# Another instruction order for the first thirteen attention units and what leads up to them

### Which function is being tuned?

```python
ln_out = _ln(hidden_states, ln_w, ln_b)
q = _fp8_linear_pertensor(ln_out, wq, wq_scale, q_in_scale)     # then _ln over each head of 128
k = _fp8_linear_pertensor(ln_out, wk, wk_scale, k_in_scale)     # then _ln
v = _fp8_linear_pertensor(ln_out, wv, wv_scale, v_in_scale)
core = _gqa(q, k, v)
qx = _fp8_linear_pertensor(ln_out, wqx, wqx_scale, qx_in_scale) # then _ln
kvx = jnp.einsum('bsi,oi->bso', cond, w_kv_x)                   # kx (then _ln) and vx
xout = _gqa(qx, kx, vx)
catq = _div_clamp_fp8(jnp.concatenate([core, xout], axis=-1), proj_smooth)
return jnp.einsum('bsi,oi->bso', catq, wproj) * (proj_in_scale * proj_w_scale)
```

### Which lines change?

Instructions of the first thirteen units, and of the preparation ahead of them, stand in another order in the lists of TensorE, ScalarE, VectorE and GpSimd. None is added or taken away, and the periodic part is as before. The diff, cut to the head of each list:

```diff
 (TensorE)
     do("ln", 1)
     do("p1", 0, 0, 1)
+    do("ln", 2)
     do("p1", 0, 1, 1)
     do("vx", 0)
     do("p1", 0, 2, 2)
-    do("ln", 2)
...
     do("ln", 3)
+    do("p1", 0, 4, 2)
+    do("p1", 0, 5, 2)
     do("p2", 0, 4)
     do("p2", 0, 0)
-    do("p1", 0, 4, 2)
     do("p2", 0, 1)
     do("p2", 0, 2)
+    do("scores", 0, 0)
     do("p2", 0, 3)
-    do("scores", 0, 0)
-    do("p1", 0, 5, 2)
     do("scores", 0, 1)
     do("p1", 0, 4, 0)
-    do("scores", 0, 2)
     do("p1", 0, 5, 0)
     do("p1", 0, 4, 1)
     do("p1", 0, 5, 1)
-    do("scores", 0, 3)
+    do("p1", 0, 6, 2)
+    do("scores", 0, 2)
     do("p2", 1, 4)
     do("turn", 0, 0)
+    do("p1", 0, 7, 2)
     do("p2", 1, 0)
     do("values", 0, 0)
+    do("scores", 0, 3)
...
 (ScalarE)
             load_w(0, 0)
+            load_w(0, 1)
             div(1)
-            load_w(0, 1)
             take_kx(0)
             take_p1(0, 0, 2)
-            load_p(0, 0)
-            load_p(0, 1)
             take_p1(0, 1, 2)
             load_w(0, 2)
             take_p1(0, 0, 0)
+            centre(1)
             load_w(0, 3)
-            centre(1)
+            div(2)
+            centre(2)
             take_p1(0, 1, 0)
-            div(2)
+            div(3)
             take_p1(0, 0, 1)
-            div(3)
-            centre(2)
             take_p1(0, 1, 1)
+            div(4)
             centre(3)
             take_p1(0, 2, 2)
-            div(4)
             take_p1(0, 3, 2)
-            load_p(0, 2)
+            take_vx(0)
+            take_p1(0, 2, 0)
+            load_p(0, 0)
+            take_p1(0, 3, 0)
             div(5)
-            take_p1(0, 2, 0)
-            take_p1(0, 3, 0)
+            take_p1(0, 3, 1)
             take_p1(0, 2, 1)
-            take_p1(0, 3, 1)
             norm_a()
-            take_vx(0)
+            load_p(0, 1)
+            take_p2(0, 0)
             take_p2(0, 4)
-            take_p2(0, 0)
             div(6)
...
 (VectorE)
-            go(ls, 3)
+            go(ls, 6)
+            go(q[0], 3)
+            go(lr)
             go(q[0], 2)
-            go(ls)
-            go(q[0])
-            go(ls, 2)
+            go(lr, 6)
+            go(q[1])
             go(lr)
-            go(q[0])
-            go(lr, 2)
-            go(q[0])
-            go(q[1], 2)
+            go(q[1])
+            go(lr)
+            go(q[1])
             go(lr)
             go(xs[0], 2)
...
+            go(c[1], 2)
+            go(c[0])
+            go(b[0], 2)
+            go(b[1])
+            go(r[0], 3)
             go(q[3])
-            go(r[0], 8)
+            go(r[0], 5)
+            go(q[4], 2)
+            go(b[2], 2)
+            go(a[2])
             go(q[4], 3)
...
 (GpSimd)
             norm_q(2, 0)
+            load_w(1, 4)
             norm_q(2, 1)
+            load_w(1, 5)
             norm_q(2, 2)
             norm_q(2, 3)
+            load_w(1, 0)
             norm_q(2, 4)
-            load_w(1, 4)
-            load_w(1, 5)
             norm_q(2, 5)
-            load_w(1, 0)
```

More of the change, by code:

```diff
@@ L131, in attention_order @@
     do("turn", 0, 2)
-    do("p1", 0, 6, 2)
+    do("scores", 0, 4)
     do("p2", 1, 2)
-    do("scores", 0, 4)
-    do("p1", 0, 7, 2)
     do("values", 0, 2)
     do("turn", 0, 3)
+    do("p2", 1, 3)
     do("scores", 1, 0)
+    do("values", 0, 3)
     do("scores", 1, 1)
-    do("p2", 1, 3)
+    do("p1", 0, 6, 0)
     do("scores", 1, 2)
-    do("values", 0, 3)
-    do("p1", 0, 6, 0)
     do("turn", 0, 4)
@@ L146, in attention_order @@
     do("p2", 2, 4)
-    do("scores", 1, 3)
     do("p1", 0, 6, 1)
     do("values", 0, 4)
-    do("project", 0, 0)
+    do("scores", 1, 3)
     do("turn", 1, 0)
     do("p1", 0, 7, 1)
+    do("scores", 1, 4)
     do("p2", 2, 0)
+    do("project", 0, 0)
     do("values", 1, 0)
     do("turn", 1, 1)
-    do("scores", 1, 4)
+    do("scores", 2, 0)
+    do("scores", 2, 1)
     do("p2", 2, 1)
-    do("project", 0, 1)
     do("values", 1, 1)
-    do("scores", 2, 0)
     do("turn", 1, 2)
     do("p1", 1, 0, 2)
+    do("p1", 1, 1, 2)
     do("p2", 2, 2)
-    do("scores", 2, 1)
-    do("p1", 1, 1, 2)
     do("values", 1, 2)
@@ L168, in attention_order @@
     do("p2", 2, 3)
+    do("project", 0, 1)
     do("values", 1, 3)
+    do("scores", 2, 2)
     do("p1", 1, 0, 0)
-    do("scores", 2, 2)
+    do("turn", 1, 4)
     do("p1", 1, 1, 0)
-    do("turn", 1, 4)
+    do("p1", 1, 0, 1)
     do("project", 0, 2)
+    do("p1", 1, 1, 1)
     do("project", 0, 3)
@@ L177, in attention_order @@
     do("values", 1, 4)
-    do("p1", 1, 0, 1)
     do("turn", 2, 0)
-    do("p1", 1, 1, 1)
     do("p2", 3, 0)
@@ L1660, in scalar @@
             take_p1(0, 0, 0)
+            centre(1)
             load_w(0, 3)
-            centre(1)
+            div(2)
+            centre(2)
             take_p1(0, 1, 0)
-            div(2)
+            div(3)
             take_p1(0, 0, 1)
-            div(3)
-            centre(2)
             take_p1(0, 1, 1)
+            div(4)
             centre(3)
             take_p1(0, 2, 2)
-            div(4)
             take_p1(0, 3, 2)
-            load_p(0, 2)
+            take_vx(0)
+            take_p1(0, 2, 0)
+            load_p(0, 0)
+            take_p1(0, 3, 0)
             div(5)
-            take_p1(0, 2, 0)
-            take_p1(0, 3, 0)
+            take_p1(0, 3, 1)
             take_p1(0, 2, 1)
-            take_p1(0, 3, 1)
             norm_a()
-            take_vx(0)
+            load_p(0, 1)
+            take_p2(0, 0)
             take_p2(0, 4)
-            take_p2(0, 0)
             div(6)
+            take_p1(0, 4, 2)
+            take_p1(0, 5, 2)
+            take_p2(0, 2)
+            take_p1(0, 4, 0)
+            take_p1(0, 5, 0)
+            exps(0, 0)
+            take_p1(0, 4, 1)
+            take_p1(0, 5, 1)
             take_p2(0, 1)
[L1685 to L1688, removed]
+            div(7)
+            take_p2(0, 3)
+            take_turn(0, 0)
             exps(0, 1)
[L1690 to L1694, removed]
+            take_p2(1, 4)
             exps(0, 2)
-            take_turn(0, 0)
-            take_p2(1, 4)
             take_p2(1, 0)
-            exps(0, 3)
             take_values(0, 0)
@@ L1704, in scalar @@
             take_turn(0, 2)
-            div(7)
+            take_values(0, 1)
+            exps(0, 3)
+            load_w(1, 4)
             take_p2(1, 2)
-            take_values(0, 1)
-            load_p(0, 3)
-            load_w(1, 4)
-            load_w(1, 5)
             take_values(0, 2)
+            take_turn(0, 3)
+            take_p1(0, 7, 2)
             exps(0, 4)
-            take_turn(0, 3)
+            take_p1(0, 6, 2)
             exps(1, 0)
-            take_p1(0, 7, 2)
-            take_p1(0, 6, 2)
             take_p2(1, 3)
             take_values(0, 3)
+            take_p1(0, 6, 0)
+            load_w(1, 5)
             exps(1, 1)
-            take_p1(0, 6, 0)
             take_turn(0, 4)
             load_w(1, 0)
+            take_p1(0, 7, 0)
             exps(1, 2)
             take_p2(2, 4)
-            take_p1(0, 7, 0)
+            take_p1(0, 6, 1)
             take_values(0, 4)
             take_turn(1, 0)
+            load_p(0, 2)
+            exps(1, 3)
+            load_p(0, 3)
             take_p1(0, 7, 1)
+            take_p2(2, 0)
+            load_w(1, 1)
             take_values(1, 0)
-            take_p1(0, 6, 1)
-            take_p2(2, 0)
-            exps(1, 3)
             take_turn(1, 1)
+            exps(1, 4)
             take_p2(2, 1)
-            load_w(1, 1)
             take_values(1, 1)
+            take_turn(1, 2)
             load_w(1, 2)
+            exps(2, 0)
             take_p2(2, 2)
-            take_turn(1, 2)
             load_w(1, 3)
+            take_turn(1, 3)
             take_values(1, 2)
-            take_turn(1, 3)
+            take_p1(1, 1, 2)
             take_p1(1, 0, 2)
-            exps(1, 4)
-            exps(2, 0)
-            take_p1(1, 1, 2)
             take_p1(1, 0, 0)
-            take_p2(2, 3)
             take_values(1, 3)
             take_p1(1, 1, 0)
+            take_p2(2, 3)
+            exps(2, 1)
             take_turn(1, 4)
-            exps(2, 1)
             take_p2(3, 4)
@@ L1755, in scalar @@
             take_turn(2, 0)
-            take_p1(1, 1, 1)
             take_p2(3, 0)
@@ L1759, in scalar @@
             exps(2, 2)
+            take_p1(1, 1, 1)
             for g in range(2):
@@ L2627, in vector @@
             go(lr)
-            go(xs[0], 2)
             go(q[1])
             go(lr)
-            go(q[1])
             go(xs[0])
             go(q[1])
+            go(lr)
             go(xs[0])
-            go(lr, 4)
+            go(lr)
+            go(a[0])
+            go(lr)
+            go(xs[0], 2)
+            go(lr)
+            go(a[1])
+            go(lr)
             go(xs[0])
[L2637 to L2640, removed]
+            go(a[1])
             go(lr, 2)
@@ L2643, in vector @@
             go(xs[0])
-            go(a[0])
+            go(b[0])
```

(133 more changed lines are left out.)

### What does the profiler show before the change?

How to read it: one execution, slowest core, us unless ns; L and a number is a source line. 1 busy time by engine, 2 the same in 40 slices (tenths; PEclk the granted TensorE clock), 3 DMA queues, 4 the chain that set the end, 5 groups by cost and what they waited for, 6 DMA issues and landing times.

```text
span 809.8 us, 14424 instructions
## 1 busy us (share of the span) xinstructions
PE 775.2 (96%) x4848; PEld 669.7 (83%) x4848; DVE 638.8 (79%) x1509; ACT 536.8 (66%) x1236; POOL 490.3 (61%) x858
## 2 busy tenths in 40 slices
PE   3678999999999999999999999999999999999997
PEld 2567888898988899888988888998888777777787
DVE  6979999889998899898989794966754568886644
ACT  6889886899678996779675555533332267986332
POOL 2589878978798885988883876433310136627510
PEclk9889999999999999999999999999999999999999
DMA  7000120012100120000200323968422000001001
GB/s 251 13 1 1 46 73 1 2 40 75 45 1 2 53 92 14 2 2 0 72 27 14 132 67 88 253 167 296 128 66 78 14 1 14 27 1 40 1 1 53
DMA packets 29224, 45.59 MB, mean 56 GB/s; under 512 B 4128, under 2 KB 18272, under 8 KB 29024
## 3 DMA queue, kind: packets, MB, share of 16 engines
q1 hardware_dynamic: 27760, 41.31, 17.3%
q10 hardware_dynamic: 1392, 3.37, 1.2%
HBM read 43.49 MB, written 1.18 MB: 55 GB/s over the span
## 4 chain that ended last, share of the span: by engine, by line
PE 86%; DVE 5%; ACT 4%; DMA 2%; POOL 1%; issue 1%; ACTq 0%; SPq 0%; DVEq 0%
PE PS L1199 19%; PE PS L1059 10%; PE PS L1269 8%; PE PS L1154 7%; PE PS L1128 7%; PE PS L1090 7%; PE PS L1081 4%; PE PS L1111 3%; PE PS L1100 3%; PE PS L1383 3%; PE PS L1138 2%; PE PS L1335 2%; PE PS L1345 1%; DMA l_KM<-share 1%; PE PS L1351 1%; PE PS L1371 1%
## 5 line engine op out<-in xcount | busy, mean ns | idle before, releaser
L3659 POOL TENSOR_SCALAR raw<-raw,mvq,rsq 128x128 f32<-128x128 f32 x312 | 200.9, 657 | 1.6
L1199 PE MATMUL PS<-xq,WH 128*128 128x512 f32 x472 | 149.4, 398 | 0.0
L1199 PEld LDWEIGHTS PS<-xq,WH 128*128 128x128 f32 x472 | 86.3, 190 | 17.5 <-issue 1.9
L1059 PE MATMUL PS<-WH,xq 128*128 128x256 f32 (+1 forms) x256 | 90.3, 369 | 8.7 <-DVE xq L2339 4.4
L1199 PE MATMUL PS<-xq,WL 128*128 128x512 f32 x236 | 92.7, 393 | 0.0
L1059 PE MATMUL PS<-WL,xq 128*128 128x256 f32 (+1 forms) x256 | 83.9, 344 | 0.0
L2439 DVE BATCH_NORM_STATS2 st<-raw 128x6 f32<-128x128 f32 x320 | 74.3, 277 | 9.8 <-ACT raw L1520 6.9
L1269 PE MATMUL PS<-xq,m_hh 128*128 128x256 f32 x384 | 70.2, 283 | 1.3 <-DVE m_hl L3321 1.2
L1520 ACT ACTIVATE raw<-PS,sca 128x512 f32<-128x512 f32 (+1 forms) x96 | 59.7, 634 | 14.5 <-PE PS L1059 13.3
L1128 PE MATMUL PS<-PT,vr 128*128 128x256 f32 x256 | 66.6, 382 | 1.8 <-ACT kT L1537 1.4
L1090 PE MATMUL PS<-kT,qT 128*128 128x256 f32 x256 | 65.2, 381 | 0.7 <-ACT P L1548 0.7
(11 more groups left out here) (316 smaller groups left out, 2110.0 us busy)
## 6 DMA issues: line engine op xcount, KB each, us to landing
wst<-in_wgu SPq DMA_DIRECT2D x24, 256.0 KB, 2.8
wst<-in_wall SPq DMA_DIRECT2D x18, 256.0 KB, 3.1
l_KM<-share SPq DMA_DIRECT2D x9, 384.0 KB, 4.1
dst<-in_wdn SPq DMA_DIRECT2D x24, 128.0 KB, 2.8
wst<-in_wkvx SPq DMA_DIRECT2D x8, 256.0 KB, 3.2
m_pre<-in_wo ACTq DMA_DIRECT2D x1, 2048.0 KB, 9.6
l_KM<-share SPq DMA_DIRECT2D x6, 256.0 KB, 6.4
l_S<-share SPq DMA_DIRECT2D x6, 256.0 KB, 6.1
```

Source lines behind the costliest of these rows:

```text
L1059: t = e.matmul(PS[:, b, o:o + n], xq[s][:, k, c * 128:(c + 1) * 128], W[:, k, w0:w0 + n], start=(k == 0 and i == 0), stop=(k == 1 and i == 1))
L1199: t = e.matmul(PS[:, b, :], W[wi][:, gu, k, :], a[:, k, cols], start=(n == 0), stop=(n == 5))
L3659: t = e.tensor_scalar(v, v, mvq[:, par, n, 0:1], rsq[:, par, n:n + 1], ALU.add, ALU.mult)
```

### How fast was the old version?

| | before |
|---|---|
| time, median of 3 runs | 813.47 us (812.93 to 813.54) |
| the profiled execution: its own time | 811.64 us |
| the profiled execution: span of the trace | 809.8 us |
| PE / PEld busy in the span | 775.2 us (96%) / 669.7 us (83%) |
| DVE / ACT / POOL busy | 638.8 us (79%) / 536.8 us (66%) / 490.3 us (61%) |
| mean granted TensorE clock | 0.989 |
| chain that ended last | PE 86%, DVE 5%, ACT 4%, DMA 2%, POOL 1% |

### What happened to the run time?

New time over old: 0.9979, so close to no change.

| | before | after |
|---|---|---|
| time, median of 22 runs each, on the same chip | 813.36 us (811.74 to 815.84) | 812.05 us (810.07 to 813.71) |
| the profiled execution: its own time | 811.64 us | 810.07 us |
| span of the trace | 809.8 us | 808.2 us |
| PE busy | 775.2 us | 775.5 us |
| mean granted TensorE clock | 0.989 | 0.991 |

The ratio of after to before is 0.9979, with a 95% interval of 0.9971 to 0.9988: faster by 1.7 us (the medians differ by 1.3 us), where 4.0 us had been forecast. The time lies within the range of the prediction, and the forecast gain is more than twice the measured one.

The account below looks back on a forecast made before the run. The prediction took TensorE to bound the kernel from 50 us on. Its terms, 2.5 + 1 + 1 - 0.5 = 4.0 us of gain, gave 809.5 us, with a range of 805.5 to 814.0.

Parts of the forecast that it names:

- TensorE bounds everything behind the first units, and a shift there is carried to the end: From 50 us on TensorE is busy nearly all the time, so the 4.0 us saved before lasts to the end.
- 2.5 us from the hole of 3.79 us ahead of the first `p2` tile: TensorE's wait ending at 48.40: two projection tiles ahead of it and an earlier `vx` copy on ScalarE save 2.5 us.
- 1 us from the sooner row statistics: VectorE's row statistics before the first quantising bring the centring at 26.39 about 1.5 us sooner; 1 us counted.
- 1.0 us from the clock: With a shorter hole TensorE's granted clock of 0.79 in 50 to 60 us improves: 1.0 of at most 2.1 us.
- 0.5 us given back as waits for VectorE's normalising: VectorE is busy 9.81 of 10 us in 60 to 70, so waits for its normalising cost about 0.5 us.
- The strongest way to the other side: VectorE and ScalarE can't follow the denser head; waits cost 2 to 3 us more than saved: 816 us; slower 0.15.

Follow-up runs that it names:

- the tail: The new order only behind the first roots, put on the kernel before with its old order up to there: 814.36 us, ratio 1.0001 (0.9987 to 1.0016).

### Why the kernel got faster by less than half of what was forecast

The main cause of the gain is one move: ScalarE's copy of `vx` (2.4 us) no longer stands between the normalising of the first heads and the copies that the first `scores` tiles need, and no longer keeps the PSUM bank of the third `p2` tile. With this copy alone put back the changed kernel took 815.57 us, a ratio to before of 1.0018 (1.0007 to 1.0029) instead of 0.9979 (0.9971 to 0.9988). So in the new order that move is worth 0.39%, 3.2 us, and the new order without it is 1.5 us slower than the old one. In the trace most of the loss was clock: with the copy put back the first `p2` and `scores` tiles took 3.35 us longer, 2.05 of it matmuls at a granted clock of 0.68 instead of 1.00, and 1.30 waits. What the move is worth in the old order was not measured. There TensorE ran eight projection matmuls, at half clock, while the copy held the bank (50.02 to 51.88).

Point by point, as the prediction had it:

- **TensorE bounds everything behind the first units, and a shift there is carried to the end.** Right. The second `kx` tile started 1.44 us sooner in the span (112.21 against 113.65) and the third 1.42 us sooner (210.69 against 212.11).
- **2.5 us from the hole of 3.79 us ahead of the first `p2` tile, by two projection tiles put into it and by the moved copy.** The copy carries this term and the tiles don't. With the two tiles put back behind the first `p2` tiles the kernel took 811.92 us, a ratio of 0.9985 (0.9965 to 1.0005), against 812.05 and 0.9979: a hole of 2.08 us opened again, and no cost was resolved, though the mean granted clock of its executions was lower (0.9893 against 0.9925). The tiles can't be emptied early: step 2 goes into the buffer of step 0, and in the changed kernel ScalarE's copy of the first of them started at 53.47, after a wait of 1.58 us for the last transposes of step 0, though its matmuls had ended near 46. Without the copy's move they even leave the wait for its bank open: with the new order behind the first roots alone, TensorE stood still 2.45 us there.
- **1 us from the sooner row statistics.** Right in its mechanism and about in its size. The centring was to come 1.5 us sooner and came 1.55 us sooner, counted from the first division. With VectorE's old order of them alone the kernel took 813.23 us, a ratio of 0.9990 (0.9977 to 1.0004) instead of 0.9979: 0.9 us, not resolved, as the intervals overlap. In the traces the centring was 1.37 us later and the second `kx` tile 1.43 us later.
- **1.0 us from the clock.** Missed in this pair of traces. The granted clock in 50 to 60 us rose from 0.79 to 1.00, but in 30 to 40 it fell from 0.98 to 0.84, and up to the second `kx` tile TensorE was busy 86.04 us instead of 85.58 for the same matmuls. So the clock gave nothing net. Over all executions the mean granted clock did rise, from 0.9903 (58 executions of the kernel before) to 0.9925 (22); what that is worth in time was not separated.
- **0.5 us given back as waits for VectorE's normalising.** This is the step that failed most. From the first `p2` tile to the second `kx` tile TensorE was idle 2.45 us before and 5.30 us after: 2.85 us came back. None of TensorE's waits in that stretch (0.3 us and longer) is for VectorE. The new ones are for ScalarE's copies (1.1 us ahead of a `p2` tile, and 0.7 us at 83.23 ahead of a `turn` tile) and for GpSimd's normalising (1.1 us). Two runs show that the order behind the first roots doesn't pay for itself. That order alone, on the old head, took 814.36 us, a ratio of 1.0001 (0.9987 to 1.0016). With the new head and the old order behind the first roots the kernel took 811.60 us, a ratio of 0.9984 (0.9966 to 1.0001), and its second `kx` tile came 0.69 us sooner than the changed kernel's. That last difference is one trace each, and the times don't resolve it.

The sum as the two traces have it: ahead of the first `p2` tile TensorE is idle 4.75 us less (0.46 of it ahead of ScalarE's first division, and so hardly the change's), where 2.5 + 1 us had been counted; 0.46 us is lost in busy time, where the clock was to give 1.0; and 2.85 us come back, where 0.5 had been counted. That makes 1.44 us at the second `kx` tile, and 0.98 us counted from the first division, beside 1.7 us by the times. So the gains of the two moves were not too high; the return of the waits was put more than 2 us too low and the clock over 1 us too high. The values of single moves (3.2 us for the copy, 0.9 us for the statistics, each with everything else in place) don't add up to the whole, since they depend on each other. Which of the moves behind the first roots costs most stays open, and so does what sooner first roots would be worth: with them handed over 1.1 us sooner GpSimd's first step took 1.12 instead of 0.32 us, and the second `kx` tile came at the same time.

The strongest way to the other side had been that VectorE and ScalarE can't follow and the change loses. With the copy left in its old place the change does lose, by waits for ScalarE and by the clock they are followed by; that it gains hangs on the copy.

### What carries over to other kernels?

Before idle time of the bounding engine is filled with later work, ask who empties that work and which buffer it goes to: if its consumer waits for the same chain, the hole only moves. Ask too what the moved work had covered in its old place. Look instead for what another engine does in series right behind the long wait, and which bank it holds: one 2.4 us copy, standing between a normalising and its first consumer and made 11 us earlier, was the move without which the whole reordering lost. And a large reordering should be cut in two and timed in halves, since a net gain can hide a half that gives nothing.

### What did the runs show of the hardware?

**VectorE and GpSimd hold each other up.** GpSimd's difference of a scaled weight and its high part takes 1.27 us in other places. Two of them took 3.93 us together in the changed kernel, beside a VectorE `tensor_tensor` of two operands that took 2.17 instead of 1.2 us. That is about what taking turns would give: 1.27 + 1.2 + 1.27 = 3.74 us, an estimate from these durations. GpSimd's row, then VectorE's:

```profile
13.79 3.93 POOL L3621 TENSOR_TENSOR WL<-P,WH 128x512 fp32r<-128x512 f32 x2 [2.01 <-ACT WH L1434]
...
14.40 2.17 DVE L2339 TENSOR_TENSOR xq<-yb,fb 128x1024 fp32r<-128x1024 bf16 x1
```

In the kernel with the new order only behind the first roots, the chain of root steps of six elements a partition, which take 0.17 us otherwise, met such a GpSimd instruction twice, where before it met one. The second, in the last step ahead of the centring, delayed it by 0.96 us with an unchanged list. VectorE's two rows, then GpSimd's:

```profile
23.73 1.16 DVE L2405 TENSOR_TENSOR nt<-rs 128x6 f32<-128x6 f32 x1
...
25.99 1.27 DVE L2376 TENSOR_TENSOR nmr<-mv,rs 128x6 f32<-128x6 f32 x1
```

```profile
23.58 1.29 POOL L3622 TENSOR_TENSOR WL<-P,WH 128x512 fp32r<-128x512 f32 x1 [4.63 <-ACT WH L1434]
25.97 1.26 POOL L3622 TENSOR_TENSOR WL<-P,WH 128x512 fp32r<-128x512 f32 x1 [1.11 <-ACT WH L1434]
```

In the kernel before, VectorE's row and GpSimd's; this step has one tensor input and was held up too:

```profile
22.80 1.28 DVE L2395 TENSOR_SCALAR rs<-mv 128x6 int32<-128x6 int32 x1
```

```profile
22.77 1.28 POOL L3622 TENSOR_TENSOR WL<-P,WH 128x512 fp32r<-128x512 f32 x1 [3.73 <-ACT WH L1434]
```

The Trainium skill, page "SBUF — State Buffer", section "Who interferes with whom", says that a VectorE instruction with two SBUF inputs contends with a GpSimd instruction that reads SBUF, that the port pair which the two share is an exclusive lock, and that the order of issue decides who blocks. These traces agree: the step with two inputs that started 0.02 us behind GpSimd's 1.26 us lasted 1.27 us, and in the run with VectorE's last root steps ahead of its last quantising step it was GpSimd's step that waited, 1.12 us under VectorE's 1.22.

**A short chain of tiny instructions is fragile.** Each link of it costs 0.2 us, or 1.2 us if it starts just behind the wrong instruction of the other engine. Two traces of kernels whose lists are the same up to the first roots differ by a microsecond for this reason, which is as much as the whole change moved. So single traces here tell apart the 3.9 us of the copy, but hardly the 0.7 us of the tail.
